# Two layer norms without centring operations, their means taken by two-column products and added back late

**Profiler page.** How to read it: one execution, slowest core, us unless ns; L and a number is a source line. 1 busy time by engine, 2 the same in 40 slices (tenths; PEclk the granted TensorE clock), 3 DMA queues, 4 the chain that set the end, 5 groups by cost and what they waited for, 6 DMA issues and landing times.

```text
span 179.0 us, 2201 instructions
## 1 busy us (share of the span) xinstructions
PE 142.2 (79%) x750; PEld 81.1 (45%) x750; DVE 122.7 (69%) x335; ACT 76.8 (43%) x126; POOL 15.9 (9%) x41
## 2 busy tenths in 40 slices
PE   0689999799970694898895695568999799789991
PEld 0382464327760221847675253336656354443420
DVE  6937798699699899999888999993324793030011
ACT  2000151566357623874942050726324546635540
POOL 4022220317000530000000000000000000000000
PEclk9999999999996558569999999999999999999998
DMA  4999953000000000000000000000000000002011
GB/s 145 280 398 366 392 211 101 22 0 0 0 0 0 4 0 0 0 2 2 0 4 0 0 0 0 0 0 5 0 4 0 0 0 0 0 0 62 0 29 29
DMA packets 7138, 9.20 MB, mean 51 GB/s; under 512 B 2388, under 2 KB 4436, under 8 KB 7128
## 3 DMA queue, kind: packets, MB, share of 16 engines
q1 hardware_dynamic: 7128, 9.07, 15.2%
HBM read 8.55 MB, written 0.52 MB: 51 GB/s over the span
## 4 chain that ended last, share of the span: by engine, by line
PE 44%; DVE 37%; DMA 6%; issue 5%; ACT 4%; SPq 1%; POOL 1%; DVEq 0%; ACTq 0%
PE bank L908 8%; DMA dist_sb<-in_dist 6%; PE bank L892 5%; PE bank L893 3%; DVE q_sc L1181 3%; PE bank L613 2%; PE bank L764 2%; PE bank L565 2%; DVE dist_sb L1172 2%; DVE q_sc L1188 2%; DVE st_sum L967 2%; DVE dist_sb L1168 2%; PE bank L675 1%; DVE proj L1068 1%; DVE hc L968 1%
## 5 line engine op out<-in xcount | busy, mean ns | idle before, releaser
L552 ACT ACTIVATE hid<-bank 128x512 f32<-128x512 f32 x32 | 17.9, 598 | 20.7 <-PE bank L893 20.5
L565 PE MATMUL bank<-spin 128*128 128x512 bf16 x68 | 16.9, 380 | 5.7 <-DVE q_sc L1181 1.8
L1294 DVE TENSOR_TENSOR h<-bank,h 128x256 f32<-128x256 f32 x4 | 1.7, 422 | 23.7 <-PE bank L918 23.7
L908 PE MATMUL bank<-hid,ffn_sb 128*64 128x512 f32 x64 | 16.8, 615 | 0.0
L892 PE MATMUL bank<-xp,w1hi 128*128 128x512 f32 x32 | 14.7, 459 | 0.4 <-ACT xp L536 0.4
L565 PEld LDWEIGHTS bank<-spin 128*128 128x128 bf16 x68 | 6.1, 99 | 15.1 <-issue 2.4
L998 DVE TENSOR_TENSOR dist_sb<-dist_sb,mask_in 128x1024 f32<-128x1024 f32 x8 | 9.4, 1220 | 4.8 <-POOL mask_in L335 4.8
L893 PE MATMUL bank<-xp,w1lo 128*128 128x512 f32 x32 | 12.6, 395 | 0.0
L1206 DVE TENSOR_TENSOR dist_sb<-bank,early_sb 128x256 f32<-128x256 f32 x16 | 6.1, 420 | 7.7 <-PE bank L769 6.9
L892 PEld LDWEIGHTS bank<-xp,w1hi 128*128 128x128 f32 x32 | 6.0, 188 | 8.6 <-ACT hid L552 5.2
L613 PE MATMUL bank<-dist_sb,neigh 128*64 128x512 f32 x32 | 9.4, 642 | 0.2 <-DVE dist_sb L998 0.2
(11 more groups left out here) (247 smaller groups left out, 326.2 us busy)
## 6 DMA issues: line engine op xcount, KB each, us to landing
dist_sb<-in_dist SPq DMA_DIRECT2D x4, 1024.0 KB, 10.9
mask_in<-in_mask SPq DMA_DIRECT2D x4, 256.0 KB, 9.7
ffn_sb<-in_ffn SPq DMA_DIRECT2D x1, 816.0 KB, 11.0
fold_sb<-in_folded SPq DMA_DIRECT2D x1, 772.0 KB, 12.7
late_sb<-in_late SPq DMA_DIRECT2D x1, 728.5 KB, 11.6
mask_in<-in_mrows SPq DMA_DIRECT2D x1, 512.0 KB, 3.6
out<-h SPq DMA_DIRECT2D x8, 64.0 KB, 1.7
early_sb<-in_early SPq DMA_DIRECT2D x1, 391.0 KB, 3.3
```

Source lines behind the costliest of these rows:

```text
L552: nc.scalar.activation(hid[:, at % HB], bank[hid_bank[at % 3]][:, :], ACT.Gelu).then_inc(S["hid_set"], 1)
L565: nc.tensor.matmul(bank[i][:, :], spin[:, 0:P], spin[:, :], start=True, stop=True)
L908: mm = nc.tensor.matmul(bank[2][j * D:(j + 1) * D, :], K["e_w2"][:, (e + j) * D:(e + j + 1) * D], hid[:, (at + j) % HB], start=False, stop ...
```

**Timings so far.**

| | before |
|---|---|
| time, median of 3 runs | 181.1 us (180.23 to 181.42) |
| profiled execution, its own time | 180.73 us |
| its span in the profile | 179.0 us |
| TensorE busy | 142.2 us (79%), 750 instructions |
| TensorE weight loads | 81.1 us (45%) |
| VectorE busy | 122.7 us (69%), 335 instructions |
| ScalarE busy | 76.8 us (43%) |
| GpSimd busy | 15.9 us (9%) |
| mean granted TensorE clock | 0.94 of full speed |

**Task.**

```python
def _layernorm(x, axis=-1, eps=1e-05):
    m = jnp.mean(x, axis=axis, keepdims=True)
    v = jnp.var(x, axis=axis, keepdims=True)
    return (x - m) / jnp.sqrt(v + eps)

# token block, end
h = (h - mu) * jax.lax.rsqrt(var + LN_EPS) * gamma + beta
h = jax.nn.silu(h)
return h @ w2 + b2
...
# attention block, end
lnx = (combined - mu) / jnp.sqrt(var + 1e-05) * ln_g + ln_b
return x + (lnx @ out_w + out_b)
...
# the whole
h = _L0_tok_ref(x, mask_BSS_b0_1, fside_BSS_rel_dist, ...)
h = h + _L0_attn_ref(_layernorm(h, axis=-1), ...)
h = h + _L0_ffn_ref(_layernorm(h, axis=-1), ...)      # top 2 of 8 experts, chosen by x @ Wg + bg
return h
```

**Change tried.** The weights and bias rows that produce `h` and the attention output are centred once (`w2c_bd`, `b2c_rows`, `outw_g`, `row_bias`), so that `h` and `h3` come out with mean 0 over the 64 features, and `centre` is gone. The means that this leaves out are computed by products with two-column weights (`w2_mean`, `out_mean`) into bank 7, collected in `tok_mean`, and added to `h3` in one operation ahead of the expert output (`y_base`). The token block's mean products of a group stand one step after its `h2` products in TensorE's order; for the first group that is behind the second group's neighbour products. The making of `outw_g` moves from `project` to `weights`.

```diff
         w1bc = sb("w1bc", [D, D])
+        w2c_bd = sb("w2c_bd", [P, P])
+        w2_mean = sb("w2_mean", [P, NH_])
+        b2c_rows = sb("b2c_rows", [P, D])
+        shift = sb("shift", [P, 2])
+        out_mean = sb("out_mean", [P, NH_])
+        h_mean = sb("h_mean", [P, NG, 8])
+        tok_mean = sb("tok_mean", [P, NG, 8])
         tables = sb("tables", [ATOMS, 2 * D])
...
 
-        st_sum = sb("st_sum", [P, 8])
         st_r = sb("st_r", [P, 8])
...
 
-        names = """spin_set pos_set ones_set w1_centred tables_mm tables_set ids_set spread_mm onehot_set neigh_mm neigh_set diag_off
-            dist_masked h1_mm h1_copied h1t_mm h1_sq h1_norm hn_mm f_set h2_mm h_set x_centred x_sq x_set
+        names = """spin_set pos_set ones_set w1_centred w2_centred out_centred tables_mm tables_set ids_set spread_mm onehot_set neigh_mm neigh_set diag_off
+            dist_masked h1_mm h1_copied h1t_mm h1_sq h1_norm hn_mm f_set h2_mm h_set h_mean_mm h_mean_set x_sq x_set
             trig_abs trig_set kang_set fold_mm fold_set fused_set
...
             ktr_mm ktr_set qtr_mm qtr_set s_mm s_masked state_mm state_set out_mm comb_sq var_mm var_read values_set th_base gcr_set stored_q
-            cct_set attn_mm h3_set hx_set
-            x2_centred x2_sq x2_scaled first_best x2t_mm x2t_set xhl_set xp1_mm xp1_set score_mm score_read mask_set xp2_mm xp2_set w1_hi w1_lo
-            hid_mm hid_set b2_hi b2_lo y_mm y_copied yt_mm y_set""".split()
+            cct_set attn_mm h3_set tok_mean_set hx_set
+            x2_sq x2_scaled first_best x2t_mm x2t_set xhl_set xp1_mm xp1_set score_mm score_read mask_set xp2_mm xp2_set w1_hi w1_lo
+            hid_mm hid_set y_base b2_hi b2_lo y_mm y_copied yt_mm y_set""".split()
         S = {n: sem(n) for n in names}
...
                 if g:
-                    act.wait_ge(S["h2_mm"], g)
+                    act.wait_ge(S["h_mean_mm"], g)
                 nc.scalar.activation(f_t[:, :], bank[7][:, :], ACT.Silu, bias=K["beta"],
...
                 yield
-                act.wait_ge(S["x_centred"], g + 1)
-                nc.scalar.activation(sq[:, :, 0:D], v8(hc[:]), ACT.Square, scale=D ** -0.5).then_inc(S["x_sq"], 1)
+                act.wait_ge(S["h_set"], g + 1)
+                nc.scalar.activation(sq[:, :, 0:D], v8(h[:, g]), ACT.Square, scale=D ** -0.5).then_inc(S["x_sq"], 1)
                 yield
...
                     act.wait_ge(S["var_mm"], g)
-                    act.wait_ge(S["attn_mm"], g)
+                    act.wait_ge(S["attn_mm"], 2 * g)
                 nc.scalar.activation(sq_c[:, :], bank[7][:, :], ACT.Square, scale=D ** -0.5).then_inc(S["comb_sq"], 1)
...
             def experts(g):
-                act.wait_ge(S["x2_centred"], g + 1)
-                nc.scalar.activation(sq[:, :, 0:D], v8(x2[:]), ACT.Square, scale=D ** -0.5).then_inc(S["x2_sq"], 1)
+                act.wait_ge(S["h3_set"], g + 1)
+                nc.scalar.activation(sq[:, :, 0:D], v8(h3[:, g]), ACT.Square, scale=D ** -0.5).then_inc(S["x2_sq"], 1)
                 act.wait_ge(S["x2t_mm"], g + 1)
...
                 pe.wait_ge(S["h1_norm"], g + 1)
-                pe.wait_ge(S["f_set"], g) if g else pe.wait_ge(S["neigh_set"], 2)
+                pe.wait_ge(S["h_mean_set"], g) if g else pe.wait_ge(S["neigh_set"], 2)
                 for c in range(NC):
...
                 pe.wait_ge(S["f_set"], g + 1)
+                pe.wait_ge(S["w2_centred"], 2)
                 if g:
...
                 for c in range(NC):
-                    mm = nc.tensor.matmul(bank[5][:, c * P:(c + 1) * P], f_t[:, c * P:(c + 1) * P], K["w2_bd"],
+                    mm = nc.tensor.matmul(bank[5][:, c * P:(c + 1) * P], f_t[:, c * P:(c + 1) * P], w2c_bd[:, :],
                                           start=True, stop=True)
...
                 yield
+                for c in range(NC):
+                    mm = nc.tensor.matmul(bank[7][:, c * NH_:(c + 1) * NH_], f_t[:, c * P:(c + 1) * P], w2_mean[:, :],
+                                          start=True, stop=True)
+                mm.then_inc(S["h_mean_mm"], 1)
                 yield
...
                 if g == 0:
-                    pe.wait_ge(S["h_set"], NG)
+                    pe.wait_ge(S["h_mean_set"], NG)
                 pe.wait_ge(S["h3_set"], g) if g else pe.wait_ge(S["h1_copied"], NG)
...
                     pe.wait_ge(S["state_set"], 3 * g)
-                    pe.wait_ge(S["comb_sq"], g)
-                    pe.wait_ge(S["cct_set"], g)
+                    pe.wait_ge(S["tok_mean_set"], g)
                 else:
                     pe.wait_ge(S["h1_norm"], NG)
-                    pe.wait_ge(S["f_set"], NG)
+                    pe.wait_ge(S["h_mean_set"], NG)
                 for k in range(2):
...
                 pe.wait_ge(S["cct_set"], g + 1)
+                pe.wait_ge(S["out_centred"], 2)
                 for c in range(NC):
...
                 mm.then_inc(S["attn_mm"], 1)
+                for c in range(NC):
+                    mm = nc.tensor.matmul(bank[7][:, c * NH_:(c + 1) * NH_], cc_t[:, c * P:(c + 1) * P], out_mean[:, :],
+                                          start=True, stop=True)
+                mm.then_inc(S["attn_mm"], 1)
                 yield
...
                     spin_products(8, 2)
-                    pe.wait_ge(S["h3_set"], 1)
+                    pe.wait_ge(S["cct_set"], 1)
                     spin_products(6, 2)
-                pe.wait_ge(S["x2_centred"], g + 1)
+                pe.wait_ge(S["h3_set"], g + 1)
                 if g == 0:
...
                 for c in range(NC):
-                    mm = nc.tensor.transpose(bank[i][:, c * P:(c + 1) * P], pair(x2, c), ident)
+                    mm = nc.tensor.transpose(bank[i][:, c * P:(c + 1) * P], pair(h3[:, g], c), ident)
                 mm.then_inc(S["x2t_mm"], 1)
...
                 pe.wait_ge(S["x2t_set"], g + 1)
+                if g:
+                    pe.wait_ge(S["tok_mean_set"], g + 1)
                 for c in range(NC):
...
                         pe.wait_ge(S["score_read"], NG)
+                        pe.wait_ge(S["tok_mean_set"], NG)
                     for c in range(4):
...
 
-            def centre(dst, src, done):
-                link(nc.vector.tensor_reduce(st_sum[:, :], src, AX_X, ALU.add))
-                nc.vector.scalar_tensor_tensor(out=dst, in0=bc(st_sum[:, :], D), scalar=-1.0 / D, in1=src,
-                                               op0=ALU.mult, op1=ALU.add).then_inc(S[done], 1)
-
             def tok_tables():
...
                                         ALU.mult).then_inc(S["w1_centred"], 1)
+                halves = K["w2_bd"].rearrange("p (b d) -> p b d", d=D)
+                link(nc.vector.tensor_reduce(w2_mean[:, :], halves, AX_X, ALU.add))
+                link(nc.vector.tensor_scalar(w2_mean[:, :], w2_mean[:, :], 1.0 / D, None, ALU.mult))
+                nc.vector.tensor_tensor(w2c_bd[:, :].rearrange("p (b d) -> p b d", d=D), halves, bc(w2_mean[:, :], D),
+                                        ALU.subtract).then_inc(S["w2_centred"], 1)
+                link(nc.vector.tensor_reduce(shift[:, 0:1], K["b2_rows"], AX_X, ALU.add))
+                link(nc.vector.tensor_scalar(shift[:, 0:1], shift[:, 0:1], 1.0 / D, None, ALU.mult))
+                nc.vector.tensor_scalar(b2c_rows[:, :], K["b2_rows"], shift[:, 0:1], None,
+                                        ALU.subtract).then_inc(S["w2_centred"], 1)
                 for n in range(4):
...
                     link(nc.vector.tensor_tensor(blocks, blocks, bc(vk_mean[:, :], D), ALU.add))
-                nc.vector.tensor_scalar(outw_g[:, :], K["out_bd"], K["ln_g"], None, ALU.mult)
                 dve.wait_ge(S["fold_mm"], 1)
-                nc.vector.tensor_tensor(row_bias[:, :], bank[3][:, P + 64:P + 64 + D], K["out_b"],
-                                        ALU.add).then_inc(S["fused_set"], 1)
+                link(nc.vector.tensor_tensor(row_bias[:, :], bank[3][:, P + 64:P + 64 + D], K["out_b"], ALU.add))
+                link(nc.vector.tensor_reduce(shift[:, 1:2], row_bias[:, :], AX_X, ALU.add))
+                link(nc.vector.tensor_scalar(shift[:, 1:2], shift[:, 1:2], 1.0 / D, None, ALU.mult))
+                nc.vector.tensor_scalar(row_bias[:, :], row_bias[:, :], shift[:, 1:2], None,
+                                        ALU.subtract).then_inc(S["fused_set"], 1)
                 nc.vector.tensor_tensor(ksk_bias[:, :], bank[3][:, P:P + 1], K["ksk_b1"], ALU.add)
...
                 dve.wait_ge(S["h2_mm"], g + 1)
-                nc.vector.tensor_tensor(v8(h[:, g]), b3(5), rows_bc(K["b2_rows"], 8), ALU.add).then_inc(S["h_set"], 1)
-                dve.wait_ge(S["h_set"], g + 1)
-                centre(v8(hc[:]), v8(h[:, g]), "x_centred")
+                if g == 0:
+                    dve.wait_ge(S["w2_centred"], 2)
+                nc.vector.tensor_tensor(v8(h[:, g]), b3(5), rows_bc(b2c_rows[:, :], 8), ALU.add).then_inc(S["h_set"], 1)
                 yield
...
```

(33 more changed lines are left out.)

**After the run.** About level: a run takes 0.48% less time than it did.

| | before | changed |
|---|---|---|
| time, median (18 runs each) | 180.87 us (179.98 to 181.42) | 179.97 us (178.77 to 180.74) |
| ratio | | 0.9952, 95% interval 0.9936 to 0.9968 |
| profiled execution, its own time; span | 180.73 us; 179.0 us | 179.91 us; 178.2 us |
| TensorE busy | 142.2 us, 750 instructions | 148.4 us, 782 instructions |
| VectorE busy | 122.7 us | 121.8 us |

The change takes 0.9 us off: a small, measured gain, where -0.2 us was forecast. First the head of the page of the changed kernel: span, busy time by engine, and the chain that ended last.

The account below looks back on a forecast made before the run. It took VectorE to bound the kernel from about 50 to 122 us, TensorE's fixed order before and behind. Terms 0.5 + 0.1 + 0.2 - 1.0 = -0.2 us gave 180.9 us, range 179.3 to 182.4.

Parts of the forecast that it names:

- That most of 5.7 us would not arrive: Whole kernel: four pairs of 128x512 VectorE operations, about 1.4 us each, 5.7 us in all; little should reach the end.
- First group, token norm: Tile ready 1.4 us earlier, but transposes had waited only 1.07 us and eight mean products stand ahead: gain about 0.
- The bias rows and the start: Centring bias rows delays what fold_set releases, 0.5 us; weight centring at the start, about 1.4 us, mostly hidden, 0.2 us.
- Second group, token norm: The pair's 1.4 us counts whole; weights-step work (about 1.3 us) and mean copy (0.2 us) offset it: net 0.1 us lost.
- First group, expert norm: VectorE bound: 1.4 us less, 0.45 us of mean work more, 1.0 us gained.
- Second group, expert norm: Transposes had waited 0.96 us; the eight mean products ahead of them cost 1.05 us: nothing gained.
- The way to the other side: Start delay not hidden, TensorE speeds up later, mean products on its path in all four places: 182.8 us.

**Why the prediction was right in range and direction, and too small in size.**

The forecast was 180.9 us, 0.2 us under the 181.1 us measured until then, between 179.3 and 182.4, "within 1%" at 0.70. Measured were 179.97 us against 180.87 (ratio 0.9952, interval 0.9936 to 0.9968). The range held losses and gains alike, so that the time fell inside it says little; the terms of the sum are the test, and of these one was wrong in sign and one was put at nothing where a gain stood.

**Main cause.** The kernel lost four centring pairs of 1.4 us each on VectorE, and the two that stood where VectorE sets the pace carry most of the gain. With the pair put back into the second group's token norm the kernel took 181.82 us, and with the pair put back into the first group's expert norm 181.44 us, against 179.92 us for the changed kernel beside them: 1.9 and 1.5 us, of which the traces give 1.43 and 0.9 to 1.3 us to the pairs. With the other two put back together it took 180.93 us: 1.0 us (0.9 in the trace) for 2.8 us of work, mostly from the second group's expert norm. So the four pairs were worth 3.2 to 3.6 us by the traces, and 4.4 us if the three differences of times are added. Most of it is paid back: without the small operations that centre weights and bias rows the kernel took 177.57 us (ratio to the kernel before 0.9824, against 0.9952), and its trace ends 2.0 us earlier; without the mean products and their adding back it took 178.7 us (ratio 0.9896), about 1.0 us less. By the times 4.4 - 2.3 - 1.0 leaves 1.1 us, beside 0.9 us measured. That this comes out so near is no proof: by the traces, with the starts of the executions aligned, 3.2 to 3.6 us stand against 2.0 and 1.6 us, which leaves next to nothing, and the effects of single edits need not add up. What each place won or lost is taken below from the changed kernel's own traces.

**That most of 5.7 us would not arrive** was the step that held. It was read from which wait ends last in each of four places, not from VectorE's 69% busy time.

**First group, token norm: gain about 0.** Right. The transposes start 0.3 us earlier (34.95 for 35.26 us), and the reduction that leads on starts at 35.78 for 35.84 us. The mean products (four, which the prediction counted as eight by their instructions) took over the slack of 1.07 us.

**The bias rows and the start: 0.5 + 0.2 us lost.** The sum was about right: 0.47 us are lost up to `h` of the second group against one profile of the kernel before, and 0.9 us against another, whose start went faster. The bias rows cost 0.53 us for the 0.5 expected; without the centring work the trace shows 0.73 us there, of which 0.20 us had been the scaling of `outw_g` in the kernel before. The 1.32 us by which the tables come later were mostly hidden: 0.25 us in that trace, for the 0.2 expected.

**Second group, token norm: net 0.1 us lost.** Wrong by 0.35 us: 0.25 us won. The pair gave its 1.44 us. The added operations cost 1.19 us from `x` to `kph` and not 1.5: they had been summed at up to 0.29 us each, but the two-column and one-column ones take 0.17 and 0.15 us, and operations that do not wait for each other start before the last has ended (the copy of the mean starts at 55.92 us and takes 0.16, the next starts at 55.99).

**First group, expert norm: 1.0 us won.** Right, where TensorE's clock allows it: 1.09 us in one profile and 0.72 us in the other. The difference is a wait of 0.40 us for the transposes. They stand in TensorE's order behind 14 constant products, and in the first profile these took 5.62 us with the granted clock at 1.2 GHz nearly throughout, and ended 3.2 us later than in the second. The prediction did not ask what else would reach the scaling last once VectorE came 1.1 us earlier.

**Second group, expert norm: nothing gained.** This term was wrong in size: 0.3 us are won. The mean products were charged with 1.05 us, the duration of a row of like products, but on the chain that ended last they stand with 0.79 us. And the wait was credited with 0.96 us only, although the transposes behind it took 0.66 us on the chain, and 0.44 us where they do not wait. 0.96 + 0.22 - 0.79 = 0.39 us; the output products ahead of the mean products take 0.09 us more than before, which leaves 0.30 us, and the traces show 0.31 us from the variance products to the end.

Added up by the starts of like operations: +0.47 - 0.25 + 0.05 - 0.72 - 0.38 = -0.83 us in the first profile of the changed kernel, and -1.23 us in the second (the 0.05 us come between 58 and 102 us, and the last term holds the 0.31 us and 0.07 us ahead of it); the forecast had +0.7 + 0.1 - 1.0 + 0 = -0.2.

**The way to the other side, 182.8 us,** did not come. The products at the start did run slowly until about 20 us, and in one variant's profile `h1` came 0.9 us later than in the changed kernel's; but this differs between executions of one kernel. In the kernel before, `h1` was copied at 21.01 us in one profile and at 20.27 us in the other; in profiles with the later tables, at 20.64 to 22.16 us.

Two statements of the Trainium skill bear on this. Its page "VectorE: DVE Perf Modes", section on the TRN2 errata, gives an fp32 tensor_tensor as (N + 151) / 0.96 ns, with N the elements of a partition. The trace agrees: 0.69 us at 512. For 8 elements the same expression gives an estimate of 0.17 us, and the rows of 128x8 operations have 0.17 us. So removing one wide operation pays for only about four narrow ones. Its page "TensorE: Matmul & The Clock Gate", section on what is actually happening, has two states, 1.2 and 2.4 GHz, set by how busy TensorE has been, and calls the number of slow products at a kernel's start run-variable. The trace agrees: granted clocks of 0.50 and 1.00 on either side of each fall, a fall that followed a stretch with TensorE busy for 0.69 of 2 us, and one whose place and length changed between executions of one kernel. One thing fits less well: in the changed kernel's first profile the clock stayed at 0.50 until about 107 us, although the rows have TensorE busy without a gap from 98 us on.

**What to carry to other kernels.**

Price the removal of an operation by the place where it stands: ask for each copy of it which wait ends last there, and what arrives next once it is gone. Moving a norm's mean into the weights is cheap in wide operations and dear in small ones: here 13 operations of 0.15 to 0.29 us on VectorE took back 2.0 us of the 3.2 to 3.6 us that the pairs had cost. Charge products in the middle of a flow with what they add to the chain (0.79 us here) and not with their row's duration (0.95 to 1.05), and credit the end of a wait also with what the products behind it take longer after a wait (0.22 us here).

**What the hardware showed that was not expected.**

- The granted clock near 100 us falls for 3 to 10 us, at a place that varies, in executions of both kernels. One profile of the kernel before has no fall there, after 2 us in which TensorE was busy for 0.76 us; another has one of 3 us, after 0.88 us, which cost nothing (7.32 us from `h3` to the scaling in both). In the changed kernel a fall of 3 us did not hold up the scaling either, and one of 10 us did, by 0.40 us. What a fall of 10 us would cost the kernel before was not seen. The long fall may be part of why its times spread over 2.0 us (178.77 to 180.74) where those before spread over 1.4; that was not tested by itself.
- At the start products take nearly twice their later time while the granted clock in the stretches reads 1.00. The products of table rows with one-hot rows (two, four instructions) took 1.98 us for the first group, at 13 to 16 us, in all profiles, and 1.08 us for the second group, at 23 to 26 us, wherever all four are recorded. From the kernel before:

```profile
13.18 1.98 PE L604 MATMUL bank<-onehot,tables 100*64 100x512 f32 x4
...
24.23 1.08 PE L604 MATMUL bank<-onehot,tables 100*64 100x512 f32 x4
```

The neighbour products behind them (eight, sixteen instructions) took from 4.32 to 5.85 us in profiles that had the same work up to there. A profile compared with another should first be aligned behind this phase.
